# Attention inside a transformer block: a slot's five units taken in steps of two, two and one, with the 16-bit matmuls at the head of each step

## The edit

The projection items are dealt to three steps instead of five units. In a step TensorE first does the weighted values (steps 1 and 2), then the masks of all units of the step, for both kinds of scores, now as the first matmul into each bank (start=True), then all scores, the transpose of the maxima (step 0), and the items. ScalarE, VectorE and SyncE take the same steps; GpSimd keeps its units.

```diff
-WORK = {p: [[] for _ in range(UNITS)] for p in SLOT_ORDER}
+STEPS = ((0, 1), (2, 3), (4,))
+WORK = {p: [[] for _ in STEPS] for p in SLOT_ORDER}
 for i, p in enumerate(SLOT_ORDER):
     for j in range(PER_SLOT[i]):
-        WORK[p][j * UNITS // PER_SLOT[i] if i else min(j, UNITS - 1)].append(SEQUENCE[sum(PER_SLOT[:i]) + j])
+        WORK[p][j * len(STEPS) // PER_SLOT[i]].append(SEQUENCE[sum(PER_SLOT[:i]) + j])
...
+            def exponentials(n, q, u):
+                bank = key_bank[(UNITS * q + u) % 2]
+                act.wait_ge(key_done, unit_no(n, q, u) + 1)
+                if u == 0:
+                    act.wait_ge(pv_done, PV_CREDITS + H * n + 2 * (q - 2) + 2)
+                nc.scalar.activation(prob_hi[:, q % 2, u, :], bank[:], ACT.Exp, scale=SOFTMAX_SCALE,
+                                     bias=P_SHIFT)
+                if u in LO_ON_DVE:
+                    act.wait_ge(lo_dve, len(LO_ON_DVE) * (PAIRS * n + q) + LO_ON_DVE.index(u) + 1)
+                else:
+                    act.wait_ge(lo_pool, len(LO_ON_POOL) * (PAIRS * n + q) + LO_ON_POOL.index(u) + 1)
+                nc.scalar.activation(prob[:, u, :], bank[:], ACT.Exp, scale=SOFTMAX_SCALE, bias=P_SHIFT)\
+                    .then_inc(prob_ready, 1)
...
+                for step, units in enumerate(STEPS):
                     key = behind(b, p, 2, first)
...
+                        for u in units:
+                            exponentials(*key, u)
...
-                    if u == 1 and turned:
+                    if step == 0 and turned:
...
+            def row_maxima(b, p, u):
+                bank = score_bank[(UNITS * p + u) % 2]
+                dve.wait_ge(score_done, unit_no(b, p, u) + 1)
+                if u == 4:
+                    last = nc.vector.reduce_max(row_max[:, p % 2, :, 1],
+                                                bank[:].rearrange("p (h k) -> p h k", h=2), AX.X)
+                else:
+                    for _, hh, t, col in (r for r in BY_QUERY if r[0] == u):
+                        last = nc.vector.reduce_max(row_max[:, p % 2, hh, t:t + 1],
+                                                    bank[:, col:col + P * (t + 1)], AX.X)
+                last.then_inc(score_taken, 1)
...
-                    if weighted and u in (2, 4):
-                        gather_output(*weighted, u // 2 - 1)
+                    if weighted and step:
+                        gather_output(*weighted, step - 1)
                     if p < PAIRS:
-                        bank = score_bank[(UNITS * p + u) % 2]
-                        dve.wait_ge(score_done, unit_no(b, p, u) + 1)
-                        if u == 4:
-                            last = nc.vector.reduce_max(row_max[:, p % 2, :, 1],
-                                                        bank[:].rearrange("p (h k) -> p h k", h=2), AX.X)
-                        else:
-                            for _, hh, t, col in (r for r in BY_QUERY if r[0] == u):
-                                last = nc.vector.reduce_max(row_max[:, p % 2, hh, t:t + 1],
-                                                            bank[:, col:col + P * (t + 1)], AX.X)
-                        last.then_inc(score_taken, 1)
-                    if not (first and p == u == 0):
-                        earlier = (work(b, p, u - 1, more) if u else work(b, p - 1, UNITS - 1, more) if p
-                                   else [(b, item) for item in WORK[PAIRS - 1][UNITS - 1]])
+                        for u in units:
+                            row_maxima(b, p, u)
...
-                    if p < PAIRS and u == UNITS - 1:
+                    if p < PAIRS and step == len(STEPS) - 1:
...
+                    if more and (p, step) == (1, 0):
                         row_stats(b + 1, (0, 1))
-                    if more and (p, u) == (1, 3):
+                    if more and (p, step) == (1, 1):
                         row_stats(b + 1, (2, 3))
                         variance(b + 1)
-                    if more and (p, u) == (3, 0):
+                    if more and (p, step) == (3, 0):
...
+            def masks(b, p, u, key):
+                if p < PAIRS:
+                    bank = score_bank[(UNITS * p + u) % 2]
+                    pe.wait_ge(score_taken, unit_no(b, p, u) + 1)
+                    nc.tensor.matmul(diagonals(bank, u, False), ident_bf[:], mask_for(mask_qk, u),
+                                     start=True, stop=False, skip_group_check=True)
+                if key:
+                    bank = key_bank[(UNITS * key[1] + u) % 2]
+                    pe.wait_ge(prob_ready, unit_no(*key, u) + 1)
+                    nc.tensor.matmul(diagonals(bank, u, True), ident_bf[:], mask_for(mask_kq, u),
+                                     start=True, stop=False, skip_group_check=True)
             def scores_by_query(b, p, u):
                 bank = score_bank[(UNITS * p + u) % 2]
                 if u == 0:
...
-                pe.wait_ge(score_taken, unit_no(b, p, u) + 1)
-                for i, (_, hh, t, col) in enumerate(r for r in BY_QUERY if r[0] == u):
+                for _, hh, t, col in (r for r in BY_QUERY if r[0] == u):
                     head, n = 2 * p + hh, P * (t + 1)
-                    nc.tensor.matmul(bank[:, col:col + n], stack[0:3 * D, 0, head, t * P:(t + 1) * P],
-                                     stack[0:3 * D, 1, head, 0:n], start=(i == 0), stop=False)
-                nc.tensor.matmul(diagonals(bank, u, False), ident_bf[:], mask_for(mask_qk, u),
-                                 start=False, stop=True).then_inc(score_done, 1)
+                    mm = nc.tensor.matmul(bank[:, col:col + n], stack[0:3 * D, 0, head, t * P:(t + 1) * P],
+                                          stack[0:3 * D, 1, head, 0:n], start=False, stop=True,
+                                          skip_group_check=True)
+                mm.then_inc(score_done, 1)
             def scores_by_key(b, p, u):
                 bank = key_bank[(UNITS * p + u) % 2]
                 if u == 0:
                     pe.wait_ge(max_in[p], 32 * (b + 1))
-                pe.wait_ge(prob_ready, unit_no(b, p, u) + 1)
-                for i, (_, hh, t, col) in enumerate(r for r in BY_KEY if r[0] == u):
+                for _, hh, t, col in (r for r in BY_KEY if r[0] == u):
                     head, n = 2 * p + hh, T - P * t
-                    nc.tensor.matmul(bank[:, col:col + n], stack[0:3 * D + 2, 1, head, t * P:(t + 1) * P],
-                                     stack[0:3 * D + 2, 0, head, t * P:T], start=(i == 0), stop=False)
-                nc.tensor.matmul(diagonals(bank, u, True), ident_bf[:], mask_for(mask_kq, u),
-                                 start=False, stop=True).then_inc(key_done, 1)
+                    mm = nc.tensor.matmul(bank[:, col:col + n], stack[0:3 * D + 2, 1, head, t * P:(t + 1) * P],
+                                          stack[0:3 * D + 2, 0, head, t * P:T], start=False, stop=True,
+                                          skip_group_check=True)
+                mm.then_inc(key_done, 1)
             def weighted_values(b, p, hh):
                 head = 2 * p + hh
@@ -782,25 +801,28 @@
                 mm.then_inc(pv_done, 1)
             def slot(b, p, first, more):
-                for u in range(UNITS):
-                    if p < PAIRS:
-                        scores_by_query(b, p, u)
+                for step, units in enumerate(STEPS):
+                    weighted = behind(b, p, 3, first)
+                    if weighted and step:
+                        weighted_values(*weighted, step - 1)
                     key = behind(b, p, 2, first)
-                    if key:
-                        scores_by_key(*key, u)
+                    for u in units:
+                        masks(b, p, u, key)
+                    for u in units:
+                        if p < PAIRS:
+                            scores_by_query(b, p, u)
+                        if key:
+                            scores_by_key(*key, u)
                     turned = behind(b, p, 1, first)
-                    if u == 1 and turned:
+                    if step == 0 and turned:
                         n, q = turned
                         pe.wait_ge(max_ready, PAIRS * n + q + 1)
                         pe.wait_ge(turn_taken, PAIRS * n + q + 1)
                         nc.tensor.transpose(turn_bank[0:4 * NT, 0:P],
                                             neg_max[:, q % 2, :, :].rearrange("p l m -> p (l m)"), ident[:])\
                             .then_inc(turn_done, 1)
-                    for n, item in work(b, p, u, more):
+                    for n, item in work(b, p, step, more):
                         do_item(n, item)
-                    weighted = behind(b, p, 3, first)
-                    if weighted and u in (1, 3):
-                        weighted_values(*weighted, u // 2)
             over_batches(pe, slot)
```

(41 more changed lines are left out.)

## The program it belongs to

```python
# x (8, 512, 512); 16 heads of 32
mod = (silu(c) @ wmod).reshape(8, 6, 1, -1); sa, ca, ga, sb, cb, gb = mod   # gates kept away from 0
h = layernorm(x) * (1 + ca) + sa
q, k, v = split(h @ W_attn.T)
att = softmax(where(causal, q @ k.T, -inf) / sqrt(32))
x = x + ga * ((att @ v) @ W_proj.T)
h = layernorm(x) * (1 + cb) + sb
x = x + gb * (relu(relu(h @ W1.T + b1) @ W2.T + b2) @ W3.T + b3)
```

## Where the time went without the edit

| | |
|---|---|
| time, median of 3 | 1679.39 us (1678.38 to 1679.89) |
| profiled execution | span 1678.1 us, from its first to its last instruction; no time of its own is on record beside the three |
| TensorE matmul / weight load, share of the span | 93% / 80% |
| VectorE, ScalarE, GpSimd, share of the span | 59%, 38%, 22% |
| attention, by the stretches of the trace | from about 45 to 860 us |
| from 235 to 710 us: TensorE's waits for VectorE | 21.4 us, of them 11.7 us at L700 |

### Profiler output for the unedited kernel

One profiled execution on the slowest core, in us unless ns is written; L12 is line 12 of the kernel. 1 busy time (PEld: TensorE's weight loads), 2 busy tenths in 40 slices (PEclk: granted clock), 3 DMA queues, 4 the chain that ended last, 5 costly groups with the idle time before them and its releaser, 6 DMA issues.

```text
span 1678.1 us, 33463 instructions
## 1 busy us (share of the span) xinstructions
PE 1561.9 (93%) x12032; PEld 1348.9 (80%) x12032; DVE 988.2 (59%) x2287; ACT 643.9 (38%) x1346; POOL 371.4 (22%) x360
## 2 busy tenths in 40 slices
PE   5499999998999998996599999999999999999998
PEld 1377777776777777874599999999999999999998
DVE  2477878778777878763754544445444444445442
ACT  2146666666666666664522221212212122121211
POOL 0225545554455554554000000000000000000000
PEclk9699999999999999996799999999999999999999
DMA  5163524243425252431610110001101011011100
GB/s 225 48 155 71 126 70 120 66 120 80 115 65 133 54 132 70 95 85 65 218 45 32 45 45 28 30 31 44 44 4 52 31 44 44 0 44 44 44 14 13
DMA packets 75273, 117.00 MB, mean 70 GB/s; under 512 B 10568, under 2 KB 27976, under 8 KB 74704
## 3 DMA queue, kind: packets, MB, share of 16 engines
q1 hardware_dynamic: 68816, 107.31, 23.4%
q10 hardware_dynamic: 6400, 8.92, 1.5%
HBM read 48.52 MB, written 16.81 MB: 39 GB/s over the span
## 4 chain that ended last, share of the span: by engine, by line
PE 50%; DVE 1%; DMA 1%; ACT 0%; SPq 0%; issue 0%; POOL 0%; DVEq 0%; POOLq 0%
PE feature L1191 32%; PE token L1172 16%; PE feature L1162 1%; PE token L1153 1%; DVE w L1103 0%; DMA b_rows<-b 0%; DMA w_ring<-wproj_t 0%; DMA w_ring<-w_t 0%; ACT w L1009 0%; DVE wproj L1103 0%; DVE y L1057 0%; SPq L933 0%; DVE attn_tiles L1081 0%; POOL mlp_rstd L970 0%; DVE gated L1093 0%
## 5 line engine op out<-in xcount | busy, mean ns | idle before, releaser
L454 POOL TENSOR_TENSOR prob_lo<-prob,prob_hi 128x512 f16<-128x512 f32 x256 | 302.8, 1186 | 373.2 <-ACT prob L536 372.1
L1191 PE MATMUL feature<-y,w 128*128 128x256 f32 x3072 | 376.4, 283 | 6.2 <-DVE w L1103 6.2
L1191 PEld LDWEIGHTS feature<-y,w 128*128 128x128 f32 x3072 | 373.0, 189 | 7.7 <-DVE w L1103 6.4
L1003 ACT ACTIVATE mlp_full<-feature,b_cols 128x256 f32<-128x256 f32 x256 | 120.1, 475 | 644.6 <-PE feature L1191 615.4
L1055 DVE CAST y<-mlp_full 128x256 fp32r<-128x256 f32 x256 | 75.2, 294 | 300.5 <-ACT mlp_full L1003 300.1
L529 ACT ACTIVATE prob_hi<-key_score 128x512 f16<-128x512 f32 x320 | 191.8, 599 | 154.8 <-PE key_score L761 150.2
L708 PE MATMUL lin<-h_parts,wqkv 128*128 128x512 f32 x768 | 228.4, 420 | 5.7 <-DVE h_parts L585 5.4
L1191 PEld LDWEIGHTS feature<-turned,w 128*128 128x128 f32 x1536 | 188.0, 190 | 5.1 <-DVE w L1103 3.8
L1191 PE MATMUL feature<-turned,w 128*128 128x256 f32 x1536 | 188.6, 283 | 3.4 <-DVE turned L1057 3.4
L536 ACT ACTIVATE prob<-key_score 128x512 f32<-128x512 f32 x320 | 191.6, 599 | 0.0
L970 POOL TENSOR_TENSOR mlp_rstd<-mlp_var_eps,mlp_minus_half 128x2 f32<-128x2 f32 x16 | 11.2, 697 | 799.1 <-DVE mlp_var_eps L1076 799.1
(11 more groups left out here) (95 smaller groups left out, 1930.7 us busy)
## 6 DMA issues: line engine op xcount, KB each, us to landing
stack<-qk_parts SPq DMA_DIRECT2D x384, 128.0 KB, 2.4
x_tiles<-x SPq DMA_DIRECT2D x32, 256.0 KB, 3.2
attn_dram<-o_rows SPq DMA_DIRECT2D x32, 256.0 KB, 2.3
attn_tiles<-attn_dram SPq DMA_DIRECT2D x16, 512.0 KB, 4.7
res_tiles<-x SPq DMA_DIRECT2D x16, 512.0 KB, 3.9
out<-res_tiles ACTq DMA_DIRECT2D x16, 512.0 KB, 2.8
wmod_sb<-wmod SPq DMA_DIRECT2D x4, 1536.0 KB, 16.5
w_ring<-w_t SPq DMA_DIRECT2D x12, 512.0 KB, 6.2
```

What stands on the lines that cost most here:

```text
L454: nc.gpsimd.tensor_tensor(prob_lo[:, key[1] % 2, u, :], prob[:, u, :], prob_hi[:, key[1] % 2, u, :], ALU.subtract).then_inc(lo_pool, 1)
L1003: nc.scalar.activation(full[:, f % 2, :], fbank[f % 4][:, 0:CH], ACT.Relu, bias=bias[:, f:f + 1])\
L1191: mm = nc.tensor.matmul(fbank[f % 4][:, 0:CH], weights[:, wl, c, f * P:(f + 1) * P], data[:, dl, c, :], start=(c == 0 and i == 0), stop=(c ...
```

## Forecast, written ahead of the run

TensorE, nearly always issuing, was taken to bound the attention loop. A gain of 43 us, less 15 for new waits and 12 in the last slots, left some 16 us: 1663 us, in a range of 1634 to 1690 us.

## On the chip

Slower: a run takes 1.6% more time than it did.

The kernel after takes 1705.87 us (median of 4 runs, 1703.6 to 1708.1), the kernel before 1679.64 us; the ratio is 1.0161 with a 95% interval of 1.0147 to 1.0175. It is slower by about 26 us. The profiled execution has a span of 1701.8 us, 23.7 us more than before. All of that has arisen by the end of the attention: the last weighted-values matmul starts at 810.5 us, before at 786.0 us.

What follows compares the result with a forecast made beforehand.

Steps and rivals of the forecast that it cites:

- The gain of the order: TensorE's attention slots: 0.08 us saved at each of nine places, 0.72 us a slot, 43 us over 60 slots.
- nine such places: Places per slot where a 32-bit matmul behind a short 16-bit one pays about 0.08 us: about 12, 3 left.
- The new waits: At a step's head, masks need both banks free; earlier transpose of the maxima waits 0.3 to 0.7 us; about 15 us.
- the earlier transpose of the maxima: Transpose some 1.4 us into a slot: new wait of 0.3 to 0.7 us in some four slots of eight, about 15 us.
- the strongest way to end slower: VectorE late with row maxima in all 60 slots, 0.75 us each, 45 us not 15: about 1693 us; slower overall 0.17.
- the 12 us: Last slots, without projections: coupling leaves ScalarE idle about 0.7 us in each of three steps over six slots, 12 us more.
- the slack: Last slots, without projections: TensorE busy 73 of 95 us instead of 91.
- the coupling: Last slots: it leaves ScalarE idle about 0.7 us in each of three steps over six slots, costing 12 us.

## Looking back

### Why the prediction was wrong

The main cause of the slower time is the grouping of the units into steps of 2, 2 and 1, with the order of work that goes with it on TensorE, VectorE, ScalarE and SyncE. With the steps alone, each mask behind its scores as before, the kernel took 1705.39 us, the time of the whole change (1705.87 us). With the new order of TensorE alone, in five units, it took 1667.79 us, against 1679 us for the kernel before. In the change as a whole TensorE's busy time fell by 12.6 us (1561.9 to 1549.3) and its idle time rose by 36.3 us (116.2 to 152.5), most of it in waits for row maxima (10.5 to 37.4 us).

**The gain of the order: right in kind, three times too large.** The prediction took 0.08 us from a 512-column score matmul that gave way after 0.32 us behind a mask and 0.24 us elsewhere, and counted nine such places a slot: 0.72 us, 43 us in all. The 0.08 us are real; key scores now give way after 0.24 us. But the order alone, in five units, did away with seven such places and brought 12 us, 0.2 us a slot and not 0.56: TensorE's busy time fell by 22 us, not 34, and 13 us of that came back as idle time. The sum took the penalty away and left the masks free of charge. In its old place a mask cost 0.04 us, as it ran while the next 32-bit weights were loading (in the kernel before a load runs from 408.91 to 409.11 us, and the mask ahead of its matmul starts at 408.91). Side by side four masks take 0.26 us, and in the run with the order alone a pair of 256 columns takes 0.15 us (421.74 to 421.89). The sum had no waits for the faster TensorE either: with the order alone it waited 5.6 us for the transposes instead of 0.4, and 6.4 us for exponentials instead of 2.7. The page "TensorE: Matmul & The Clock Gate" of the Trainium skill, section "Weight-path perf modes — Fast Weight Load (FWL) and DoubleRow", has a fast weight load for 128 weights of a type other than FP32, about 2x as measured. The trace agrees; these are two groups by form of the kernel after, 235 to 710 us, with 194 ns for 32-bit weights and 98 ns for 16-bit ones:

```profile
L766 PEld LDWEIGHTS score<-stack 96*128 96x128 f32 x334 | 61.3, 194 | 8.8
L756 PEld LDWEIGHTS key_score<-mask_kq,ident_bf 128*128 128x128 bf16 x210 | 20.6, 98 | 1.9 <-ACT prob L532 1.9
```

**The new waits: the step that failed.** The prediction named that a step's masks need both banks free, but priced only the earlier transpose of the maxima, 15 us. That wait came to 6.7 us (21.0 us with the steps alone). TensorE's wait for the row maximum of the slot's last unit came to 36.3 us, where all its waits for row maxima were 10.5 us before. This is what the prediction gave as the strongest way to end slower (VectorE late with row maxima, 0.75 us a slot, 1693 us), with too small a chance; but not by way of its busy engine. VectorE had no more work than before (980.8 us over the program instead of 988.2) and was busy for less of each stretch, 68.5 us of 95 instead of 73.5. A busy share did not show the danger; the idle time did. In a stretch of 475 us VectorE stood 64.7 us (39.8 before) in front of the q and k subtractions and 35.5 us (7.7 before) in front of those for v; its waits for ScalarE rose from 89 to 110 us in all, as 31 us of another kind went away. It waited in program order for ScalarE's copies, which now come behind the exponentials of two units and, in the first step, the issue of two transfers (1.4 us). The prediction counted such a copy only at its own 0.6 us and had no term for the wait. The page "TensorE: Matmul & The Clock Gate" of the Trainium skill, section "Architectural detail: the array is 16× 32×32, not 1× 128×128", calls the queues of ScalarE and VectorE strict FIFO. The trace agrees, with a 2.88 us stand before a subtraction while the scores for the next row maxima were already under way.

The long waits also cost by the clock, which the prediction left out. After a wait of 2.29 us for a row maximum the granted clock was 0.50, and a 512-column key-score matmul took 0.43 us from its start to the next instead of 0.24. From 110 us to the last slots there were about 27 us at that level instead of 17, an estimated 5 us of the loss.

Whether the way over ScalarE's copies is real was tried, and it is, but it is not all: with VectorE making the q and k copies itself the changed kernel fell from 1705.87 to 1697.42 us, while the same edit raised the kernel before by 8 to 10 us. The waits for the v copies it left as they were, 37.7 us. What makes up the rest of the 26 us was not isolated. Each other reordering inside the steps raised the time and moved the wait: row maxima ahead of the gathering of weighted values, 1728.81 us, with 50.8 us of waits for that gathering; ScalarE's copies between the exponentials, 1712.18 us, with 63.8 us of waits for exponentials; the transpose behind the items, 1721.59 us. This fits a round trip from TensorE over ScalarE and VectorE back to TensorE without slack, but no run takes the round trip away inside the steps. Moving the two transfers to SyncE gave 1701.47 us and settled nothing: waits for row maxima fell to 25.2 us, but the transfers came late there (20.1 us of waits for them).

**The order's gain did not add to the steps' loss.** The prediction summed 43, 15 and 12. The steps alone cost 26 us, the order alone gained 12, both together cost 26. In the steps the order took TensorE's busy time from 1571.3 to 1549.3 us and its idle time rose from 130.8 to 152.5 us: where other engines set the pace, TensorE's saved time becomes waiting.

**The last slots: the 12 us did not come, and the slack was misread.** The prediction read the slots without projections from a window of 710 to 805 us, in which TensorE is busy for 73 us. But the last weighted-values matmul starts at 786.0 us, the end of the attention (not about 860 us), and TensorE then stands up to 794.1 us, 7.8 us of it waiting for a transfer. From 740 to 780 us it is busy for 33.9 us of 40. The last four spacings of the transposes add up to 29.7 us, against 32.3 us before, but not at one clock: the mean granted clock there was 1.00 after and 0.84 before. If TensorE bound these slots, an estimated 5 us of the 32.3 are the clock, so the coupling cost at most some 3 us there.

### What to carry to other kernels

When several in-order engines hand work round, a coarser grouping can lengthen each hand-over even where no engine gets more to do, as it did here; look for idle time ended by another engine's work in the middle of a program, not at busy shares. Price an operation that ran hidden behind another and is moved at its own time in the new place, not at what it cost while hidden. And try the parts of a two-part change apart: here one part gained 12 us by itself, and the other cost 26 us and left nothing of that gain.

### What the runs showed of the hardware

In the kernel before, a 16-bit mask of 128 or 256 columns gave way to a 32-bit score matmul after 0.04 us; in the kernel after it gave way to another mask after 0.06 us (128 columns) and 0.11 us (256). The issue of two 4 KB transfers held ScalarE for 1.29 to 1.44 us, more than two exponentials of 512 columns (599 ns each). A wait shown as idle time falls short of the real one on TensorE, since the ends of matmuls are modelled: in the kernel after 0.78 us were shown where two masks started 1.0 us apart, which take 0.06 us when nothing is waited for. After TensorE had waited 2.29 us, the granted clock was 0.50 from 378 to 380 us and 1.00 again from 381 to 383 us, and at 0.50 a 512-column key-score matmul gave way after 0.43 us instead of 0.24.
